# A step sum moved to VectorE, inputs read inside SBUF, and one buffer for the expert outputs of layer 0

**Profile.** How to read it: one execution, slowest core, us unless ns; L and a number is a source line. 1 busy time by engine, 2 the same in 40 slices (tenths; PEclk the granted TensorE clock), 3 DMA queues, 4 the chain that set the end, 5 groups by cost and what they waited for, 6 DMA issues and landing times. The chain is left out here.

```text
span 1898.5 us, 23020 instructions
## 1 busy us (share of the span) xinstructions
PE 1621.6 (85%) x6584; PEld 1015.4 (53%) x6585; DVE 1218.6 (64%) x2016; ACT 1030.1 (54%) x1681; POOL 1169.0 (62%) x1141
## 2 busy tenths in 40 slices
PE   5688888888888999999992688888888888599996
PEld 3233333333347998888881233333333338566664
DVE  4699999999986531111115399999999996411012
ACT  4788888888852212222222788888888862022112
POOL 2599999999962002444435499999999982222310
PEclk7799999999995999999996799999999995599997
DMA  5788888888974105777765788888888882423413
GB/s 136 186 189 189 192 191 190 189 193 186 194 189 132 59 26 166 218 222 221 220 172 128 179 194 188 191 194 191 189 193 188 192 173 92 139 74 123 126 63 109
DMA packets 105253, 312.47 MB, mean 165 GB/s; under 512 B 19532, under 2 KB 75228, under 8 KB 93788
## 3 DMA queue, kind: packets, MB, share of 16 engines
q1 hardware_dynamic: 92616, 292.79, 63.7%
q0 software_dynamic: 12544, 18.63, 4.3%
HBM read 258.83 MB, written 52.51 MB: 164 GB/s over the span
## 5 line engine op out<-in xcount | busy, mean ns | idle before, releaser
L724 POOL TENSOR_TENSOR mamba_dbu<-mamba_rep 128x462 f32<-128x462 f32 x640 | 681.3, 1090 | 37.3 <-DMA mamba_rep<-bc_rows 23.4
L826 DVE TENSOR_TENSOR_SCAN mamba_state<-mamba_state,mamba_carry,mamba_dbu 128x462 f32<-128x462 f32 x440 | 500.7, 1170 | 6.1 <-ACT mamba_state L651 4.1
L534 PE MATMUL mamba_ysum<-mamba_hc,all_sel 128*128 128x462 f32 x880 | 395.4, 560 | 93.2 <-DVE mamba_hc L812 93.2
L651 ACT ACTIVATE mamba_state<-mamba_rep,all_m_acol 128x462 f32<-128x462 f32 x640 | 387.8, 637 | 147.3 <-DVE mamba_hc L812 106.7
L534 PEld LDWEIGHTS mamba_ysum<-mamba_hc,all_sel 128*128 128x128 f32 x880 | 161.2, 190 | 295.3 <-DVE mamba_hc L812 160.4
L812 DVE TENSOR_TENSOR mamba_hc<-mamba_state,mamba_rep 128x924 f32<-128x924 f32 (+1 forms) x240 | 247.3, 1030 | 0.0
L823 DVE TENSOR_TENSOR_SCAN mamba_last<-mamba_state,mamba_last,mamba_dbu 128x462 f32<-128x462 f32 x200 | 230.5, 1153 | 0.0
L1444 DVE TENSOR_TENSOR moe_h<-moe_sg,moe_up 128x512 f32<-128x512 f32 x62 | 42.6, 687 | 287.1 <-PE moe_up L1253 279.2
L719 POOL TENSOR_TENSOR mamba_hcp<-mamba_last,mamba_rep 128x462 f32<-128x462 f32 x200 | 214.9, 1074 | 0.8
L529 PE MATMUL mamba_ysum<-mamba_hcp,all_sel 128*128 128x462 f32 x400 | 187.5, 550 | 0.0
L1214 POOL DMA_INDIRECT token_rows<-moe_eo,moe_row x44 | 69.8, 1587 | 136.7 <-ACT moe_eo L1387 100.6
(11 more groups left out here) (243 smaller groups left out, 2487.4 us busy)
## 6 DMA issues: line engine op xcount, KB each, us to landing
mamba_rep<-bc_rows SPq DMA_DIRECT2D x168, 462.0 KB, 13.9
mamba_rep<-dt_rows SPq DMA_DIRECT2D x168, 462.0 KB, 7.8
weights_wgu<-in_L_gu_dram SPq DMA_DIRECT2D x88, 512.0 KB, 3.9
dt_rows<-mamba_dd SPq DMA_DIRECT2D x176, 115.5 KB, 2.3
weights_w<-in_L_w_dram SPq DMA_DIRECT2D x16, 1024.0 KB
mamba_xs<-seq_scratch SPq DMA_DIRECT2D x92, 116.0 KB, 9.7
seq_scratch<-mamba_y SPq DMA_DIRECT2D x40, 116.2 KB, 4.5
normed_rows<-xn SPq DMA_DIRECT2D x16, 288.0 KB, 6.5
```

The lines of the kernel that those rows point to most:

```text
L534: nc.tensor.matmul(ysum[:, 0:TC], sel[:, i % NG, :], hc[:, hc_slot(k, n), :], start=False, stop=end).then_inc(hc_summed, 1)
L651: nc.scalar.activation(state[:, state_bank(k, i), 0:TC], rep[:, par * REP_ROWS + i % NG, :], ACT.Exp, scale=m["acol"][:, i:i + 1]).then_in ...
L724: pool.tensor_tensor(dbu[:, i % 4, :], rep[:, first + NG + i % NG, :], rep[:, first + 2 * NG + i // NG, :], ALU.mult).then_inc(dbu_ready, 1)
L826: nc.vector.tensor_tensor_scan(bank, bank, dbu[:, i % 4, :], carry[:, i:i + 1], ALU.mult, ALU.add).then_inc(scan_done, 1)
```

**Old kernel.**

| What | Value |
|---|---|
| median of three runs | 1903.13 us |
| profiled execution | 1900.62 us, span 1898.5 us |
| VectorE busy | 1218.6 us (64%) |
| TensorE busy (matmul) | 1621.6 us (85%) |
| ScalarE busy | 1030.1 us (54%) |
| GpSimd busy | 1169.0 us (62%) |
| mean granted TensorE clock | 0.928 |

**Task.**

```python
# Mamba block, both layers (d = 128 channels, n = 16 states, 4 images of 2305 positions)
u, z = split(seq @ in_proj_w.T); u = silu(causal_conv4(u) + conv_b)
dt, Bm, Cm = split(u @ x_proj_w.T)
dt = softplus(dt @ dt_proj_w.T + dt_proj_b)
h = exp(dt * A) * h + (dt * u) * Bm        # a scan over the positions
y = (sum_n(h * Cm) + u * D) * silu(z);  out = y @ out_proj_w.T
# experts of layer 0: top 2 of 8 and one shared expert, 4 * 576 tokens of 256 channels
out = out + comb[:, e:e+1] * ((silu(xf @ w_gate[e]) * (xf @ w_up[e])) @ w_down[e])
out = out + (silu(xf @ sg) * (xf @ su)) @ sd
```

**Change tried.** VectorE sums the step terms of chunks 0 and 1 (`prep_step`); later chunks still use TensorE. Inputs of chunks 0 to 2 are copied to `xs` from the padded sequence in SBUF, not from HBM. Several points at which the fronts do this work are moved, layer 1's weights among them, and the waits for the stored sequence move from ahead of the scans into them. All expert outputs of layer 0 go to one buffer; a scatter waits for the landing of the one before it, and GpSimd adds the loaded rows to T directly.

```diff
-    fetched, ready, summed = [sem(f"fetched{k}") for k in range(LOADS)], sem("ready"), sem("summed")
-    FROM = 2 if l == 0 else 1
-    src, lead = (g["to"], JUNK) if l == 0 else ([g["last"]], SPARE)
+    fetched, ready = [sem(f"fetched{k}") for k in range(LOADS)], sem("ready")
+    src, lead = (g["to"], JUNK) if l == 0 else (g["last"], SPARE)
...
-            pool.wait_ge(fetched[t // GT], 16 * FROM)
-            pool.tensor_tensor(rows[:, t, :], rows[:, t, :], more[t // GT][:, t % GT, :], ALU.add).then_inc(summed, 1)
+            pool.wait_ge(fetched[t // GT], 16)
+            pool.tensor_tensor(T[:, t, :], T[:, t, :], rows[:, t, :], ALU.add).then_inc(ready, 1)
...
-            dve.wait_ge(summed, t + 1)
-            ins = nc.vector.tensor_tensor(T[:, t, :], T[:, t, :], rows[:, t, :], ALU.add)
-        else:
+        if l == 1:
             dve.wait_ge(fetched[t // GT], 16)
-            ins = nc.vector.scalar_tensor_tensor(out=T[:, t, :], in0=rows[:, t, :], scalar=g["share"][:, t:t + 1],
-                                                 in1=T[:, t, :], op0=ALU.mult, op1=ALU.add)
-        ins.then_inc(ready, 1)
+            nc.vector.scalar_tensor_tensor(out=T[:, t, :], in0=rows[:, t, :], scalar=g["share"][:, t:t + 1],
+                                           in1=T[:, t, :], op0=ALU.mult, op1=ALU.add).then_inc(ready, 1)
...
+        MM_STEPS = ("u", "z", "dt", "bc", "add")
+        ACT_STEPS = ("u", "z", "abs", "relu", "exp", "one", "bc", "ln", "less", "dd")
+        MMS, ACTS, D_STEPS = len(MM_STEPS), len(ACT_STEPS), 3
+        EARLY = 2
+
+        def mm_at(k, step):
+
+            return START + MMS * k - min(k, EARLY) + MM_STEPS.index(step) + 1
+
+        def act_at(k, step):
+
+            return START + ACTS * k - 2 * min(k, EARLY) + ACT_STEPS.index(step) + 1
...
-            flat = [x[0:TT, :, :].rearrange("p n c -> p (n c)") for x in (hc, last, hcp, dbu)]
-            more = [flat[i][:, j * GT * C:(j + 1) * GT * C].rearrange("p (n c) -> p n c", n=GT)
-                    for i, j in ((0, 0), (0, 1), (0, 2), (1, 0), (1, 1), (1, 2), (2, 0), (3, 0))]
-            tiles = expert_tiles(nc, a, g, ctx, 0, room[0:TT, 0:NT * C].rearrange("p (n c) -> p n c", n=NT), more)
+            tiles = expert_tiles(nc, a, g, ctx, 0, room[0:TT, 0:NT * C].rearrange("p (n c) -> p n c", n=NT))
...
-        RESTS = NCH - 3 + (4 if l == 0 else 0)
-        AT_W, AT_U0, AT_DT0, AT_U1, AT_DT1, AT_DTU0 = ((7, 11, 14, 18, 20, 19), (99, 11, 14, 18, 20, 19))[l]
+        AT_W, AT_U0, AT_DT0, AT_U1, AT_DT1, AT_STEP0, AT_DTU0 = ((7, 8, 13, 18, 23, 6, 19), (99, 8, 13, 18, 23, 6, 23))[l]
...
+                    if k < 3:
+                        src = sq[:, 0, k * TC + s:k * TC + s + CW - 1]
+                    else:
+                        src = g["seq"][bass.ds(k, 1), :, s:s + CW - 1].rearrange("o c n -> (o c) n")
...
-            store_seq(0, 0)
-            sp.wait_ge(seq_stored[0], 16)
+            sp.wait_ge(placed, 2 * 2)
             load_xs(0)
-            store_seq(0, 1)
-            store_seq(0, 2)
-            sp.wait_ge(seq_stored[1], 16)
-            sp.wait_ge(front_mm, START + MM_Z)
+            sp.wait_ge(placed, 2 * 4)
+            sp.wait_ge(front_mm, mm_at(0, "z"))
             load_xs(1)
...
+            for b in range(B):
+                sp.wait_ge(seq_stored[b], 16 * (CPB if b else CPB - 3))
+            if l == 0:
+                sp.wait_ge(zeros_stored, 16 * 3)
...
-                for part in range(2):
-                    own = slice(JUNK + part * B * HW // 2, JUNK + (part + 1) * B * HW // 2)
-                    sp.dma_start(g["to"][1][own, :].rearrange("(p r) c -> p (r c)", p=P),
-                                 zeros[:, 0:B * HW // 2 // P * C]).then_inc(rows_stored, 16)
-                sp.wait_ge(rows_stored, 16 * 5)
+                sp.wait_ge(rows_stored, 16 * 2)
...
                 if s == AT_U1:
-                    pe.wait_ge(minus_ready, 1)
-                    prep_add(0)
                     prep_u(1)
                     prep_z(1)
                 if s == AT_DT1:
+                    if l == 0:
+                        tiles["tensor_weights"](pe, 1)
                     prep_dt(1)
                     prep_bc(1)
-            if l == 0:
-                tiles["tensor_weights"](pe, 1)
-            prep_add(1)
+            pe.wait_ge(minus_ready, 1)
             prep_u(2)
...
-                prep_less(k)
+                if l == 0 and k == 1:
+                    tiles["scalar_weights"](act, 1)
                 prep_bc(k)
                 prep_ln(k)
...
-                    prep_dd(0)
                     prep_silu(1)
                 if s == AT_DT1:
                     prep_rest(1)
-            prep_dd(1)
-            if l == 0:
-                tiles["scalar_weights"](act, 1)
...
-                            prep_less(k + 2)
                             prep_bc(k + 2)
                         if i == AT_LN:
                             prep_ln(k + 2)
+                            prep_less(k + 2)
...
+                if k < EARLY:
+                    pool.wait_ge(front_dve, START + D_STEPS * (k + 1))
+                else:
+                    pool.wait_ge(front_act, act_at(k, "dd"))
                 pool.tensor_tensor(dd[:, 1, :], dd[:, 0, :], u[:, k % UBUFS, :], ALU.mult).then_inc(front_pool, 1)
...
+            if AT_DTU0 >= NT:
+                prep(0)
             prep(1)
...
+            def prep_step(k):
+
+                done = START + D_STEPS * k
+                dve.wait_ge(front_act, act_at(k, "one"))
+                nc.vector.scalar_tensor_tensor(out=rr[:, :], in0=rr[:, :], scalar=1.0, in1=ex[:, :],
+                                               op0=ALU.subtract, op1=ALU.subtract).then_inc(front_dve, 1)
+                dve.wait_ge(front_dve, done + 1)
+                dve.wait_ge(front_act, act_at(k, "ln"))
+                nc.vector.tensor_tensor(ab[:, :], ab[:, :], rr[:, :], ALU.subtract).then_inc(front_dve, 1)
+                dve.wait_ge(front_dve, done + 2)
+                if k > 0:
+                    dve.wait_ge(dt_stored, 16 * NG * k)
+                nc.vector.tensor_tensor(dd[:, 0, :], ab[:, :], rx[:, :], ALU.add).then_inc(front_dve, 1)
...
+                if k == AT_STEP0:
+                    prep_step(0)
...
             normalise(NT // GT - 1)
+            prep_step(1)
             if l == 0:
                 tiles["vector_weights"](dve, 1)
                 dve.wait_ge(tiles["act_copied"], 2)
-            for k in range(3):
-                dve.wait_ge(seq_stored[k], 16)
-            dve.wait_ge(seq_rest, 16 * RESTS)
...
+                            if k == 0:
+                                dve.wait_ge(xs_loaded, 32 * 3)
+                            if c == 0:
+                                dve.wait_ge(seq_stored[b], 16 * (CPB if b else CPB - 3))
                             gate(k)
...
-                if r >= 2:
-                    pool.wait_ge(added[r % 2], 16 * (r // 2))
-                pool.indirect_dma_start(out=g["to"][r % 2][:, :], out_offset=bass.IndirectOffsetOnAxis(ap=row[:, r:r + 1], axis=0),
-                                        in_=eo[:, r % 2, :], in_offset=None, compute_op=ALU.add).then_inc(added[r % 2], 16)
-            for par in range(2):
-                pool.wait_ge(added[par], 16 * (RTILES // 2))
+                if r >= 1:
+                    pool.wait_ge(added, 16 * r)
+                pool.indirect_dma_start(out=g["to"][:, :], out_offset=bass.IndirectOffsetOnAxis(ap=row[:, r:r + 1], axis=0),
+                                        in_=eo[:, r % 2, :], in_offset=None, compute_op=ALU.add).then_inc(added, 16)
+            pool.wait_ge(added, 16 * RTILES)
...
-                    act.wait_ge(added[par], 16 * (m - HALF))
+                    act.wait_ge(added, 16 * (n - STILES - 1))
...
-        g["to"] = [nc.dram_tensor(f"token_rows{i}", (JUNK + B * HW, C), F32, kind="Internal").ap() for i in range(2)]
+        g["to"] = nc.dram_tensor("token_rows", (JUNK + B * HW, C), F32, kind="Internal").ap()
```

More of the change, by code:

```diff
@@ L223, in x_tiles, with expert_tiles @@
             "act_copied": act_copied, "vec_steps": vec_steps}
-def expert_tiles(nc, a, g, ctx, l, rows, more=None):
+def expert_tiles(nc, a, g, ctx, l, rows):
     sb, ps, sem = memory(nc, ctx, f"combine{l}", g["used"])
     T, LOADS = g["T"], NT // GT
-    fetched, ready, summed = [sem(f"fetched{k}") for k in range(LOADS)], sem("ready"), sem("summed")
-    FROM = 2 if l == 0 else 1
-    src, lead = (g["to"], JUNK) if l == 0 else ([g["last"]], SPARE)
+    fetched, ready = [sem(f"fetched{k}") for k in range(LOADS)], sem("ready")
+    src, lead = (g["to"], JUNK) if l == 0 else (g["last"], SPARE)
     def group(tile, k):
@@ L239, in sync @@
             own = slice(lead + k * GT * TT, lead + (k + 1) * GT * TT)
-            for i, dst in enumerate((group(rows, k), more[k] if more else None)[0:FROM]):
-                sp.dma_start(dst, src[i][own, :].rearrange("(n p) c -> p n c", p=TT)).then_inc(fetched[k], 16)
```

(123 more changed lines are left out.)

**After the run.** The edit hardly moved the run time (-0.32%).

The changed kernel took 1895.66 us, the median of five runs (1893.03 to 1899.86), against 1902.73 us for the kernel before (five runs, 1901.5 to 1903.33): a ratio of 0.9968, 95% interval 0.9957 to 0.9978. That is 7 us, where 18 were forecast. The profiled execution of the changed kernel took 1898.83 us, 3.2 us over its median; that of the kernel before took 1900.62 us, 2.1 us under its own.

What follows compares the result with a forecast made beforehand. It took the fronts to be bound by step rows stored and replicated before VectorE's scans, and layer 0's routed tiles by TensorE. 1903 - 9 - 18 + 10 = 1886 us; it said 1885, between 1866 and 1908.

Steps and rivals of the forecast that it cites:

- The two fronts: Starts of layers 0 and 1, where VectorE's scans await chunk 0's step rows: 27 us gained, 9 plus 18.
- The wait at the scatters: Routed tiles of layer 0: each scatter waits for the previous one, 0.23 us for each of 43, 10 us lost.
- the 12 waits of 44: Routed tiles: waits before a scatter that ended with a landing, read as a landing taking about one interval, 5.91 us.
- The feared other side: Routed tiles: landings take about 6.9 us while weights stream, 43 us lost against 27 gained, 1919 us; slower given 0.15.
- The front of layer 0: Before layer 0's first scan at 75.03 us: 9 us gained of VectorE's 12.99 us idle time.
- VectorE's wait of 12.99 us for ScalarE: Front of layer 0: ScalarE stands behind chunk 1's sums on TensorE, then loads layer 1's weights; 9 us counted as gain.
- The front of layer 1: Before layer 1's scan at 1080.86 us: 18 us gained of 27.20 us idle time.
- two idle stretches of VectorE, 27.2 us: Front of layer 1: 14.79 us behind GpSimd's token adds and 12.41 us for stored rows and chunk 1's sums; 18 counted.
- The sum: Whole kernel: 1903 - 9 - 18 + 10 = 1886 us, stated as 1885 us; faster given 0.8.

**Why the prediction was right in its direction and wrong in its size.**

**The main cause.** The forecast was a gain of 18 us; 7 were measured. The two fronts were counted at 27 us and give 14.6 in the profiles, some 5 of them through the one buffer; the wait that comes with this buffer, of each scatter (the indirect DMA that adds a tile's expert outputs into HBM) for the landing of the last, costs 12.1 us there. So the gain is that of the moved step sums, inputs and places in the fronts, some 8 us, and the one buffer with its wait adds nothing to it that can be told. With these moves alone and two buffers kept the kernel took 1895.54 us against 1903.68 before (ratio 0.9959, 0.9946 to 0.9971); the whole change took 1895.66 against 1902.73 (0.9968, 0.9957 to 0.9978). In the profiles the one buffer and its wait lengthen the routed tiles by 12 us (254.2 us before, 254.5 with the moves alone, 266.3 with the whole change) and shorten layer 1's front by 5.1 us (70.93 to 65.87 us from its first load to its third scan, the one whose decay ScalarE makes behind chunk 2's activations). With the old fronts the one buffer and its wait cost 4.9 us (1908.58 against 1903.68 us).

**The wait at the scatters: forecast 10 us, measured 12.1.** The term held in sign and size, but in part by luck. That landings come close to one interval was read from the 12 waits of 44 that a label puts down to a landing. They show no such thing: the scatter there waited for the one before the last, and each of the 44 started 0.28 us after ScalarE's tile, so no landing set any of them. With each scatter waiting for the last one, a landing came 5.4 us after its scatter's start in the median, the next scatter some 0.8 us later, and the interval went from 5.91 to 6.19 us, 0.28 us a tile where 0.23 were forecast. With only this wait changed and two buffers kept, the routed tiles took 266.8 us and the kernel 1916.75 us, so it is the wait and not the shared buffer. The path to TensorE is the gather behind the scatter on GpSimd: TensorE's waits for gathered rows rose from 11.9 to 23.4 us. The feared other side, 1 us on every one of 43 tiles, would have needed a landing 6.9 us after each start. The Trainium skill (DMA: Bandwidth & Descriptors, Anatomy of one DMA — SWDGE (gpsimd) path) fits a DMA issued on GpSimd by 2.0 + bytes / 436e3 us; for these 128 KB that makes an estimate of 2.3 us. The landings here disagree, with a median of 5.4 us for an indirect one that adds into HBM while weights load.

**The front of layer 0: forecast 9 us, measured 3.6 to the first scan and 1.7 to the third.** This is a step that failed. The forecast removed VectorE's wait of 12.99 us for ScalarE, kept 4 of it for VectorE's sums and the rows' way through HBM, and did not ask when VectorE would come to the sum it had been given. ScalarE had the last term ready at 35.82 us; VectorE began the sum at 48.47, after seven groups of tiles. So chunk 0's steps were stored at 51.70 us, later than before the change (46.41), and it was 70.05 us when ScalarE, which had waited 2.23 us for their rows, began the first decay. The inputs of chunk 2, whose projection it waited for by 2.44 us, took back half of what the first scan had gained. With the sum two groups earlier, and GpSimd's product of it at tile 13 and not 19, the first scan began at 68.96 instead of 71.45 us and the third at 73.73 instead of 78.09. That is 6.1 us in all, not 9, even with the rows early: ScalarE places tiles until 66.8 us there. The same code of this front also gave times 2.0 us apart (third scan at 79.79, 81.80 and 81.83 us with the old front, 78.09 and 80.19 with the new one), so these gains are told no closer than that.

**The front of layer 1: forecast 18 us, measured 14.9 to the first scan and 12.9 to the third.** The forecast took away two idle stretches of VectorE, 27.2 us, and kept 9 of them for ScalarE's work on the 24 tiles and the step rows' way through HBM. The mechanism was right; this kept part was mis-sized by 5 us. Each part alone, by the third scan, brings about 8: the moved sums, inputs and places 7.9 us (78.80 to 70.93), the one buffer 8.1 us (78.80 to 70.74). Together they bring 12.9, not 16: behind both stands the same next limit, shown below. The buffer's part is a pace: GpSimd's powers, one after each three tiles, were 4.68 us apart before,

```profile
1020.93 1.22 POOL L697 TENSOR_TENSOR mamba_srstd<-mamba_vare,mamba_mhalf 96x3 f32<-96x3 f32 x1 [0.70 <-DVE mamba_vare L772]
...
1025.61 1.21 POOL L697 TENSOR_TENSOR mamba_srstd<-mamba_vare,mamba_mhalf 96x3 f32<-96x3 f32 x1 [0.71 <-DVE mamba_vare L772]
```

with GpSimd's add and VectorE's add in series, and 3.25 us apart after, with GpSimd's add alone:

```profile
1026.99 1.22 POOL L699 TENSOR_TENSOR mamba_srstd<-mamba_vare,mamba_mhalf 96x3 f32<-96x3 f32 x1
...
1030.24 1.21 POOL L699 TENSOR_TENSOR mamba_srstd<-mamba_vare,mamba_mhalf 96x3 f32<-96x3 f32 x1
```

With the old fronts and one buffer the powers are 3.23 us apart, with the new fronts and two buffers 4.67, so the pace is the buffer's.

What ended the gain is seen on ScalarE after the change:

```profile
1037.27 0.65 ACT L569 ACTIVATE mamba_u<-mamba_front,all_m_vec 128x462 f32<-128x462 f32 x1 [5.33 <-PE mamba_front L468]
...
1065.90 3.69 ACT L628 ACTIVATE mamba_y<-mamba_state 64x192 f32<-64x192 f32 x10
1069.62 1.28 ACT L638 ACT_TABLE_LOAD   x1
1073.64 1.22 ACT L650 ACTIVATE mamba_state<-mamba_rep,all_m_acol 128x462 f32<-128x462 f32 x2 [2.74 <-DMA mamba_rep<-dt_rows]
...
1078.88 0.65 ACT L569 ACTIVATE mamba_u<-mamba_front,all_m_vec 128x462 f32<-128x462 f32 x1 [2.72 <-PE mamba_front L468]
```

ScalarE places tiles until 1069.6 us, so without any wait for rows the first decay could have begun only 2.74 us earlier. The rows were late because chunk 0's step store was. The DMA queue's timeline after the change:

```profile
1048.55 1.71 SPq L366 DMA_DIRECT2D mamba_rep<-bc_rows  x4
...
1053.82 2.56 SPq L359 DMA_DIRECT2D dt_rows<-mamba_dd  x4
...
1062.45 1.71 SPq L374 DMA_DIRECT2D mamba_rep<-dt_rows  x4
1064.29 1.13 SPq L344 DMA_DIRECT2D mamba_xs<-mamba_y  x2
```

From the first store to the replication that waits for it 8.6 us passed, with the 4 x 462 KB of the other replication issued 5.3 us ahead; before the change 4.3 us passed (1055.94 to 1060.23), with that replication 9.5 us ahead. The other kernels go the same way: 7.7 us with it 5.4 us ahead (new fronts, two buffers), 4.3 us with it 9.9 us ahead (old fronts, one buffer). That the one replication held up the store is argued from these rows and was not tried by itself.

**The sum.** Forecast 9 + 18 - 10 = 17 us. The profiles show 1.7 + 12.9 - 12.1 = 2.5 us in these three stretches, and the two profiled executions are 1.8 us apart; the medians show 7.1, because the changed kernel was profiled 3.2 us over its median and the kernel before 2.1 us under its own. The routed tiles alone took 266.3, 266.8, 268.3 and 270.6 us in four executions with the wait, one of each kernel that has it. What the wait costs a median execution stays open: with the old fronts and two buffers it cost 13.1 us (1916.75 against 1903.68), but with the new fronts the medians leave it only some 5, the 5.1 us by which one buffer shortens layer 1's front and 0.1 between the two times.

**What to carry to other kernels.**

When work moves to another engine, ask where in that engine's program it lands and when the engine gets there: a sum that was ready at 35.8 us and begun at 48.5 gave back most of its front's gain. An idle stretch that goes is worth only the distance to the next limit, and that distance is read from the engine that ends last behind it, not from the stretch. A shared buffer that spares a later stage loads and adds (5 to 8 us here) has its price where it is filled, if every write must wait for the one before (12 us over 44 tiles): set both against each other in the same profile. And a label that names what ended a wait is checked against the times: here 12 labels named a landing where the scatter had started 0.28 us after another engine's output, each time.

**What the runs showed of the hardware.**

An indirect DMA that adds 128 rows of 1 KB into HBM, issued while weights stream, landed 5.4 us after its start in the median of 44, and one that waited for it started some 0.8 us later; together that is more than an interval of the tile loop, 5.9 us in the mean before the change. With two buffers in turn the median was 5.6 us. Waiting for the landing cost as much with the other buffer as target (266.8 us of routed tiles) as with its own (266.3 to 270.6).
